# A Mamba block with a feed-forward layer: the conv input moves into the feed-forward buffer, and the drive ring has eight tiles

## The edit

The buffer `hidden` becomes a view of a wider buffer in which three floats stand ahead of each of the six tiles. The first four tiles are also the conv input, and the three floats ahead of tiles 0 to 4 are zeroed once; a zero strip between two tiles serves both. `x_in` as a buffer of its own goes, and the raw integer `w_down` lands in `h` in place of `hidden`. The space goes to `drive`, which has eight tiles: POOL waits for the scan of eight slots back in place of four. `decay` keeps four tiles, `b_wide` four steps. No lag and no place of a piece is changed.

```diff
+DRIVES = 8
...
-        x_in = sb("x_in", [P, J, L + 2 * PAD])
...
-        drive = sb("drive", [P, RING, L])
+        drive = sb("drive", [P, DRIVES, L])
...
-        hidden = sb("hidden", [P, H, L])
+        wide = sb("wide", [P, PAD + H * (L + PAD)])
+        hidden = wide[:, PAD:].rearrange("p (i c) -> p i c", c=L + PAD)[:, :, 0:L]
         gated_t = hidden[:, 0:J, :]
-        normed = hidden[:, J:H, :].rearrange("p i (t d) -> p (i t) d", d=D_MODEL)
+        x_in = hidden[:, 0:J, :]
+
+        def normed(t):
+            return hidden[:, J + t // 2, t % 2 * D_MODEL:(t % 2 + 1) * D_MODEL]
...
-        down_i32 = hidden[:, :, :].rearrange("p a b -> p (a b)")[:, 0:H * D_MODEL].bitcast(I32)
+        down_i32 = h[:, :, :, :].rearrange("p a j t -> p (a j t)")[:, 0:H * D_MODEL].bitcast(I32)
...
-            pool.memset(x_in[:, :, 0:PAD], 0.0)
-            pool.memset(x_in[:, :, L + PAD:L + 2 * PAD], 0.0).then_inc(consts_made, 1)
+            for i in range(J):
+                pool.memset(wide[:, i * (L + PAD):i * (L + PAD) + PAD], 0.0)
+            pool.memset(wide[:, J * (L + PAD):J * (L + PAD) + PAD], 0.0).then_inc(consts_made, 1)
...
-                wait(pool, scan_made, row.count(SLOTS, slot + 2 - RING))
-                at = slot % RING
+                wait(pool, scan_made, row.count(SLOTS, slot + 2 - DRIVES))
+                at = slot % DRIVES
...
-                    act.activation(x_in[:, arg, PAD:PAD + L], BANK(f), ACT.Copy).then_inc(done, 1)
+                    act.activation(x_in[:, arg, :], BANK(f), ACT.Copy).then_inc(done, 1)
...
-                    taps = x_in[:, arg, :]
+                    taps = wide[:, arg * (L + PAD):(arg + 1) * (L + PAD) + PAD]
...
-                dve.tensor_tensor_scan(pair(h[:, step % 2], j), pair(decay, bank), pair(drive, bank), 0.0,
+                dve.tensor_tensor_scan(pair(h[:, step % 2], j), pair(decay, bank), pair(drive, slot % DRIVES), 0.0,
```

More of the change, by code:

```diff
@@ L657, in piece @@
                     pe.wait_ge(ln["in" if name == "x_t" else "x1"]["normed"], row.count(1, 1))
-                    source = x if name == "x_t" else normed
+                    source = (lambda t: x[:, t, :]) if name == "x_t" else normed
                     for t in range(T):
-                        last = pe.transpose(banks[:, f.bank, t * P:(t + 1) * P], source[:, t, arg * P:(arg + 1) * P], ident[:, :])
+                        last = pe.transpose(banks[:, f.bank, t * P:(t + 1) * P], source(t)[:, arg * P:(arg + 1) * P], ident[:, :])
                 elif name == "in_proj":
@@ L803, in normalise @@
                 for t in range(T):
-                    last = dve.tensor_scalar(into[:, t, :], src[:, t, :], mean_vars[kind][:, t, 0:1], rstds[kind][:, t:t + 1], ALU.subtract, ALU.mult)
+                    last = dve.tensor_scalar(into(t), src(t), mean_vars[kind][:, t, 0:1], rstds[kind][:, t:t + 1], ALU.subtract, ALU.mult)
                 return last
@@ L814, in piece @@
                         return
-                    normalise("in", row.count(1, 1), x, x).then_inc(ln["in"]["normed"], 1)
+                    normalise("in", row.count(1, 1), lambda t: x[:, t, :], lambda t: x[:, t, :]).then_inc(ln["in"]["normed"], 1)
                     if row.i is None and row.number == 0:
@@ L864, in piece @@
                         return
-                    normalise("x1", row.count(1, 1), x1, normed).then_inc(ln["x1"]["normed"], 1)
+                    normalise("x1", row.count(1, 1), lambda t: x1[:, t, :], normed).then_inc(ln["x1"]["normed"], 1)
                 elif name == "up_proj":
```

## What the kernel has to compute

```python
x = x + layernorm(mamba(layernorm(x)))
x = x + layernorm(ffn(layernorm(x)))

# mamba: xz = u @ in_proj.T; x_in (512 channels), z; a forward and a backward branch, each:
xc = silu(causal_conv4(x_in))                     # 4 taps, zeros ahead of the start
dt_raw, B, C = split(xc @ xp_w.T, 64, 16, 16)
dt = softplus(dt_raw @ dt_w.T + dt_b)
h = exp(dt * A) * h + (dt * xc) * B               # per channel and per state (16), over time
y = sum_n h * C + D * xc                          # times silu(z), both branches summed, @ out_proj.T
# ffn: (silu(x @ w_gate.T) * (x @ w_up.T)) @ w_down.T, hidden width 768, int weights times 1/127
```

## Baseline

| | before |
|---|---|
| time, median of 3 runs | 2239.13 us (2238.47 to 2245.37) |
| profiled execution: its own time / its span | 2241.17 us / 2238.9 us |
| DVE busy | 2114.1 us, 94% |
| PE busy | 1670.5 us, 75% |
| POOL busy | 1437.1 us, 64% |
| ACT busy | 1238.5 us, 55% |
| mean granted TensorE clock | 0.856 |
| POOL idle ahead of the drive product, until a scan ended | 619.8 us, 435 times |
| DVE idle ahead of a scan, until a drive product ended | 1.7 us, 3 times |
| from 320 to 1926 us: DVE busy | 1566.7 of 1606 us |

### Its profile

One profiled execution on the slowest core, in us unless ns is written; L12 is line 12 of the kernel. 1 busy time (PEld: TensorE's weight loads), 2 busy tenths in 40 slices (PEclk: granted clock), 3 DMA queues, 4 the chain that ended last, 5 costly groups with the idle time before them and its releaser, 6 DMA issues. The chain is left out here.

```text
span 2238.9 us, 26218 instructions
## 1 busy us (share of the span) xinstructions
PE 1670.5 (75%) x6976; PEld 1029.6 (46%) x6976; DVE 2114.1 (94%) x2239; ACT 1238.5 (55%) x1908; POOL 1437.1 (64%) x701
## 2 busy tenths in 40 slices
PE   7668667787777877778777777777877787777557
PEld 2344454353544445444454545435454444545444
DVE  4999999999999999999999998999999999999983
ACT  3656745547555574645756465463756547564321
POOL 0676865767667676666857677576775757667640
PEclk9979868989878998799888898898998889888558
DMA  3101110111111111011110111111111011101100
GB/s 113 48 27 36 34 55 30 29 43 34 53 33 34 38 44 45 27 35 43 42 40 29 42 35 40 43 29 43 37 50 34 25 44 37 43 30 35 41 19 10
DMA packets 55600, 86.72 MB, mean 39 GB/s; under 512 B 7954, under 2 KB 21522, under 8 KB 55444
## 3 DMA queue, kind: packets, MB, share of 16 engines
q1 hardware_dynamic: 55444, 84.92, 12.8%
HBM read 80.18 MB, written 4.72 MB: 38 GB/s over the span
## 5 line engine op out<-in xcount | busy, mean ns | idle before, releaser
L484 POOL TENSOR_TENSOR drive<-dtx,b_wide 128x1024 f32<-128x1024 f32 x512 | 1216.0, 2375 | 684.9 <-DVE h L748 619.8
L748 DVE TENSOR_TENSOR_SCAN h<-decay,drive 128x1024 f32<-128x1024 f32 x512 | 1165.7, 2277 | 15.3 <-issue 9.9
L518 ACT ACTIVATE decay<-dt,a_neg 128x511 f32<-128x511 f32 x1024 | 662.8, 680 | 709.6 <-DVE h L748 702.5
L612 PE MATMUL h_t<-ident,h 128*128 128x128 f32 x4096 | 696.2, 310 | 417.3 <-DVE acc L772 389.0
L612 PEld LDWEIGHTS h_t<-ident,h 128*128 128x128 f32 x4096 | 522.8, 158 | 787.6 <-DVE acc L772 484.0
L772 DVE SCALAR_TENSOR_TENSOR acc<-h_t,c_nat,acc 128x512 f32<-128x512 f32 x1020 | 705.0, 730 | 11.9 <-PE h_t L612 11.5
L650 PE MATMUL banks<-x_in,conv_diag 128*128 128x512 f32 x512 | 257.8, 625 | 12.5 <-ACT xc L555 9.9
L650 PEld LDWEIGHTS banks<-x_in,conv_diag 128*128 128x128 f32 x512 | 93.8, 202 | 97.5 <-issue 77.9
L650 PE MATMUL banks<-normed_t,w_gate 128*128 128x512 f32 x192 | 110.4, 695 | 21.6 <-ACT sp_e L580 20.8
L650 PE MATMUL banks<-w_down,hidden 128*128 128x256 f32 x384 | 112.3, 448 | 16.8 <-DVE hidden L871 12.9
L650 PE MATMUL banks<-normed_t,w_up 128*128 128x512 f32 x192 | 106.6, 679 | 15.2 <-ACT hidden L598 15.2
(11 more groups left out here) (82 smaller groups left out, 1236.3 us busy)
## 6 DMA issues: line engine op xcount, KB each, us to landing
b_wide<-b_rows SPq DMA_DIRECT2D x256, 256.0 KB, 3.1
x<-in_u SPq DMA_DIRECT2D x16, 512.0 KB, 4.8
out<-x SPq DMA_DIRECT2D x16, 256.0 KB, 2.3
w_in<-in_in_proj_w SPq DMA_DIRECT2D x1, 1024.0 KB, 5.9
acc<-in_w_gate SPq DMA_DIRECT2D x1, 768.0 KB, 5.8
acc<-in_w_up SPq DMA_DIRECT2D x1, 768.0 KB, 8.0
hidden<-in_w_down SPq DMA_DIRECT2D x1, 768.0 KB, 9.6
w_out<-in_out_proj_w SPq DMA_DIRECT2D x1, 512.0 KB
```

The costliest lines, as they stand in the source:

```text
L484: pool.tensor_tensor(drive[:, at:at + 2, :], dtx[:, r, j:j + 2, :], b_wide[:, step % RING, :].unsqueeze(1).broadcast_to([P, 2, L]), ALU.mu ...
L518: act.activation(decay[:, slot % RING, lo:lo + L - 1], dt[:, r, j, lo:lo + L - 1], ACT.Exp, scale=a_neg[:, r, j, n:n + 1]).then_inc(decay_ ...
L612: last = pe.transpose(h_t[:, number % 2, j * P:(j + 1) * P], h[:, step % 2, j, t * P:(t + 1) * P], ident[:, :])
L748: dve.tensor_tensor_scan(pair(h[:, step % 2], j), pair(decay, bank), pair(drive, bank), 0.0, ALU.mult, ALU.add).then_inc(scan_made, 2)
```

## Timing with the edit

Change in run time: -1.8%.

| | before | after |
|---|---|---|
| time, median | 2239.7 us (4 runs) | 2199.84 us (2198.85 to 2202.77, 4 runs) |
| ratio, 95% interval | | 0.9824 (0.9804 to 0.9844) |
| profiled execution: own time / span | 2241.17 / 2238.9 us | 2200.45 / 2198.7 us |
| DVE busy | 2114.1 us | 2087.9 us |
| DVE idle (span less busy) | 124.8 us | 110.8 us |

The kernel is 40 us faster, 1.8%. The span fell by 40.2 us: 26.2 us of DVE's own busy time, with the same 2239 instructions, and 14.0 us of its idle time.

What follows compares the result with a forecast made beforehand. VectorE was taken to bound the kernel, with gains only in its busy time: some 5 us a row, 35 us over seven rows, discounted to 31, giving 2208 us (between 2190 and 2235).

Steps and rivals of the forecast that it cites:

- The main cause: VectorE's softplus operation waits on GpSimd's drive product; with eight drive tiles the product ends ahead of it; about 31 us saved.
- the new layout: Padded buffer: changes addresses, not work, and was given nothing.
- five of eight softplus operations: Per row, about five of eight softplus pieces run alone, GpSimd waiting at dt; 1.15 us gained each.
- the sum: Per row: five times 1.15 less about 1.3, plus 0.7, some 5 us; over seven rows 35 us, discounted to 31.
- The 48 us: VectorE's 64 softplus calls: time lost over their best time, 92.1 - 64 x 0.68, or 48 us.
- The operations that come clean: Softplus operations that run alone on VectorE: five times 1.15 us gained a row.
- The close forward softplus operations: Last forward softplus pieces, close together: GpSimd runs without a pause, one may lose over 1 us; about 1.3 a row.
- The layernorm of `x`: Layernorm operation on VectorE, 401 ns in the median and 1467 at most: 0.7 us gained a row.
- VectorE's idle time: 39 us of 1606 in the middle rows; the deeper drive ring removes no wait worth naming.
- The discount: Cut of the summed gain over seven rows, from 35 us to 31.
- The way to the slower side: GpSimd works back to back; half of 60 softplus operations wait a whole product: 36 us more, 2275 us; slower 0.06.

## Afterwards

### Why the prediction was right in its cause, and where its sum missed

The forecast was 2208 us (2190 to 2235) and faster; the measured time is 2199.84 us.

**The main cause was right.** The forecast said that the time would come out of one VectorE operation of the softplus, which reads two SBUF tiles and waited on GpSimd's drive product; with eight drive tiles that product would finish ahead of it. The operation's median fell from 1827 to 681 ns and its busy time from 92.1 to 67.0 us. With eight tiles kept and only the product ahead of GpSimd's dt operation held back as before, 8 of the 64 products of a row, the kernel took 2250.16 us, 50 us more than the changed one. VectorE was busy 49.3 us longer in it, 43.2 us of that in the softplus operation, 6.2 us in the layernorm's. And with four drive tiles and dt moved ahead of that product, the kernel took 2205.95 us, against 2239.98 for the kernel before. The collision is the cause of the gain; the depth of the ring is only one way to move it.

The Trainium skill, page "SBUF — State Buffer", section "Who interferes with whom", says that VectorE with two SBUF inputs and a GpSimd instruction that reads SBUF shut each other out by an exclusive lock, and that the order of issue decides which of them waits. The traces agree: the softplus operation, 0.68 us alone, took 1.83 us and ended 0.54 us after the product, while the scan, with one input in PSUM, kept a mean of 2277 to 2279 ns in every kernel.

**TensorE's clock is not the cause.** Its mean granted clock was 0.856 of full speed in the profiled execution before and 0.869 in the one after. But the kernel of 2250.16 us was granted 0.859, and the one of 2205.95 us 0.857.

**That the new layout is worth nothing** was right: with four tiles in the new layout the kernel took 2239.06 us, ratio 0.9994 (0.9984 to 1.0004).

**That about five of eight softplus operations of a row would come clean** was right: in the middle rows three of the four backward ones (the other was clean already) and the first two forward ones went from about 1.85 to 0.68 us. With the product held at the second forward softplus alone the kernel took 2209.01 us, 9.2 us more, for seven such operations longer by 1.15 us, which makes 8.

**The step that missed is the sum.** Its terms make 36 us over seven rows (it wrote 35) and were then discounted to 31; 40 came. (The 48 us that it read as lost in the softplus operation are 48.6.) By the profiled executions, each term and what it measured:
- The operations that come clean, forecast at 5 x 1.15 us a row, or 40 us: 38 us in the last seven rows. The first row, which the sum left out, gave 4.4 us more.
- The close forward softplus operations, forecast to cost 1.3 us a row, or 9 us: not one but two got longer, the third forward one by 9.0 us in all and the fourth by 8.6 us. Only the fourth cost time. At the third, ScalarE's chain from GpSimd's dt to the decay tiles holds the next scan at 9.14 to 9.15 us after the end of the second operation (9.06 to 9.07 us in one row), in the kernel before, the changed one and the one with a single product held. The longer third operation filled an idle 1.43 us: the scan's idle time put down to "issue" fell from 9.9 us to nothing. That the cost came near the forecast is partly luck.
- The layernorm of `x`, forecast at 0.7 us a row, or 5 us: 5.3 us. Its four operations gave back 1.03 us (2.40 to 1.37 us) in six rows and lost 1.0 in one.
- The gate's product, which the sum left out, lost 4.0 us, 0.35 to 0.9 us a row in six rows: GpSimd, released further, ran five products without a pause up to it.
- VectorE's idle time, which the forecast put at nothing worth naming, fell by 14.0 us. 9.9 us of that are the idle time that the longer third operation filled. The other 4.1 us are real: VectorE waited 3.2 us less for transposes (11.5 to 8.3), 2.2 less for decay tiles (7.5 to 5.3) and 1.5 less for drive tiles (1.7 to 0.2), with some of it given back elsewhere.

So 26.2 us of busy time and 9.9 of filled idle time make 36 us of shorter collisions that counted, as many as the undiscounted terms, and 4 us of waits came on top. The discount and the zero for idle time were the error. That the rest met the terms so closely is luck in part: the first row's gain and the gate's loss were both left out and cancel.

**The way to the slower side** was a GpSimd that works back to back, so that half of the softplus operations wait for a whole product, 2275 us. It was real in kind: with its benefit held back, running ahead made the kernel 10 us slower than before. It stayed small because only two softplus operations and the gate of a row lie where GpSimd has no pause: 15 of the 64 softplus operations took 1.7 to 2.15 us after the change, in place of 0.8.

### What to carry to other kernels

An engine at 94% busy may still hold time that is no work: compare an operation's least and median duration, and look at what the neighbour runs when it is long. A VectorE operation that waits on GpSimd in this way (here one with two SBUF inputs, and the layernorm's with one) should stand where GpSimd is waiting, best for that very operation; moving one GpSimd operation ahead of another did nearly what four more buffers did. Let GpSimd run ahead only with an eye on what its work will then lie under.

### What the runs showed of the hardware

- In the kernel before, the third and the fourth forward softplus operation of a row met a sum and a product of GpSimd that followed each other without a gap. The operation ended 0.55 us behind the sum, after 0.80 us in all, and did not wait for the product too. In the changed kernel, where the operation in flight was a product, it took up to 2.15 us, where it takes 0.68 us alone; GpSimd's next operation was then dt, which needs its result.
- The wait goes both ways. In the kernel before, a product that was issued while the softplus operation was still under way took 2.81 us for 2.36.
- Two SBUF tiles are not needed for such a wait. The layernorm's operation of `x` reads one tile, beside two scalars for each partition, and took 1.44 us behind a product where it takes 0.40 us alone; it ended 0.15 us after the product. The layernorm's statistics (`BATCH_NORM_STATS2`), which read the same tile, kept a mean of 410 to 412 ns beside GpSimd's work.
- The three floats of offset between the tiles of `hidden` changed nothing that can be measured (ratio 0.9994, interval 0.9984 to 1.0004).
